# A graph layer on one core: the edge counting moved behind the first group of products, and the zeros moved to another queue

## The chip, the core and the metric

One core of one Trainium2 chip runs the whole program once. The metric is device time in microseconds (us). The kernel before was run three times: median 1249.25 us, from 1248.95 to 1251.52. The engines are TensorE (PE, with its weight loads as PEld), VectorE (DVE), ScalarE (ACT), GpSimd (POOL) and SyncE (SP), which here only issues DMAs.

## The reference, cut to what matters

```python
xn = _layernorm(x)                      # x: 1250 x 1024
# graph layer, twice: 20000 edges (src, dst)
agg  = segment_sum(h[src], dst)         # = A @ h, where A[dst, src] counts edges
mean = agg / max(degree, 1)
out  = h @ W_self + mean @ W_neigh + b  # relu after the first
# linear attention on xn
Q, K, value = elu(xn@Wq+bq)+1, elu(xn@Wk+bk)+1, xn@Wv+bv
V   = Q * sum(K*value) / (Q*sum(K) + 1e-6)
mix = gelu(V @ Wo + bo)
x   = x + out + mix
x   = x + ffn(_layernorm(x))            # quantized feed-forward part, 384 wide
```

## The kernel before, in words

The gather and segment sum are done as a matrix product with a 1250 x 1250 matrix of edge counts, which the kernel builds itself. A key for each edge is worked out on VectorE (`key_r`), written to DRAM (`key_scratch`), and read back broadcast to all partitions (`key_b`, in eight parts of 2500 keys, two buffers; `load_keys(p)` on SyncE, L456 to L461). `cells(p)` on VectorE (L1170 to L1187) counts, for 20 columns of 125 keys each, how often a key occurs in its column (20 instructions on L1179), and works out the cell to write. GpSimd then sends 160 scatters (L594), one for each column of 125 edges, that add counts into two zeroed copies of the matrix in DRAM (`at_scratch`). The two copies take turns, so scatter c waits until scatter c-2 has landed. The copies are zeroed by 12 DMAs from the tile `zeros` (L584). Later SyncE loads both copies back in ten slices (`load_parts(s)`, L503 to L516), and `counts(s)` on VectorE (L1189 to L1197) adds them into the tile `AT`. `load_parts(0)` waits for all 160 scatters.

The first stage on TensorE is 32 products (`product(c)`, L918 to L929): xn, turned so that features lie on partitions, times a 128-column chunk of one of four matrices (Wq, Wk, Wv, W_self0). Four products make a group g, of eight groups. A product is 72 matmuls: each matrix and xn are split into a high and a low float16 part, and three of the four combinations are summed. Even products use one accumulator of three PSUM banks, odd products the other, so product c waits until the result of product c-2 has been read.

ScalarE and VectorE work around it. For each chunk, ScalarE squares it (`norms`, L636 to L652) to find a scale; TensorE sums over partitions (`sums`); VectorE makes the scales (`prepare_scale`); ScalarE writes the high part (`chunk_hi`) and VectorE the low part (`chunk_lo`), which frees the buffer `raw` that the chunk was loaded into. There are four such buffers, filled by SyncE in a fixed order (the ring, `load_ahead`). For product 4g ScalarE reads the accumulator into `Qs` (L754); the K part and V part follow, and the result goes to `VT` (`v_high`, `v_low`). The S part is written to DRAM (`store_s`).

The second stage is eight half products of ten tiles each (`half_product`, L975 to L1006); tile i is 24 matmuls into one of six banks. Tile i waits until the tile i-6 has been read out: for the first twenty that is `mix_out` on VectorE (L1395 to L1401), which adds the result into `x_acc`. VectorE runs `counts(0)` in its round 13, ahead of `mix_out(13)`, and tile 19 needs `mix_out(13)`.

All orders are written out by hand in the code of each engine; the waits are semaphores. Every engine works in order.

Of the kernel before, what the change touches and what calls it, by code (L numbers as in the profile page):

```python
# [13 lines left out]
P = 128  # L14
# [24 lines left out]
def build(nc, x, src, dst, Ws0, Wn0, b0, Ws1, Wn1, b1, Wq, bq, Wk, bk, Wv, bv, Wo, bo, wgate, wup, wdown, out):  # L39
# [3 lines left out]
    KC = D // P  # L43
    NT = 10
    TP = N // NT
    NP = N + 6
    ET, EP = 160, E // 160
# [19 lines left out]
    with ctx:  # L67
# [281 lines left out]
        def landed(eng, r):  # L349
            eng.wait_ge(raw_in[r % NR], 16 * (r // NR + 1))  # L350
# [61 lines left out]
        def _(sp):  # L412
# [54 lines left out]
            load_keys(1)  # L467
            load_ahead(4)
# [5 lines left out]
            for g in range(KC):  # L474
                for p in (2 * g + 2, 2 * g + 3):
                    if p < NPC:
                        load_keys(p)
                load_ahead(6 if g == 0 else 5)
                store_s(g)
# [71 lines left out]
        def _(pool):  # L551
# [26 lines left out]

            pool.wait_ge(zeros_set, 1)
            pool.wait_ge(x_in[NT - 1], 32)  # L580
            landed(pool, at["chunk", 0, 3])
            for b in range(2):
                for h in range(NZ):
                    pool.dma_start(at_scr[b].rearrange("(h p c) o -> h p (c o)", h=NZ, p=P)[h],  # L584
                                   zeros[:, :]).then_inc(zero_out[b], 16)
# [23 lines left out]
        def _(act):  # L609
# [138 lines left out]
            norms(2, (0, 1))  # L748
            for g in range(KC):
                par = g % 2  # L750
                act.wait_ge(xn_done, 4 * g + 1)
# [4 lines left out]
                if g + 1 < KC:  # L756
                    norms(g + 2, range(4) if g > 0 else (2, 3))
# [135 lines left out]
        def _(pe):  # L893
# [50 lines left out]

            pe.wait_ge(key_ok, 1)
            pe.wait_ge(xt_free, NT - 1)
            for h in range(2):
                mm = pe.transpose(bank(6)[:EP, h * EH:(h + 1) * EH], key_r[:, h, :], ident32[:EH, :EH])
            mm.then_inc(key_turned, 1)
# [3 lines left out]
            product(1)  # L953
            for c in range(2, 4 * KC):
                product(c)
                g, i = divmod(c, 4)
                if i == (2 if g == 0 else 1) and g + 1 < KC:
                    sums(g + 2)
                if (g, i) == (KC - 1, 0):
                    w_sums(WO_)  # L960
# [143 lines left out]
        def _(dve):  # L1104
# [122 lines left out]
            dve.wait_ge(key_turned, 1)  # L1227
            steps(dve.tensor_copy(key_c[:, :], bank(6)[:EP, 0:ET]))
            cells(0)
            cells(1)  # L1230
# [120 lines left out]
            for g in range(KC):  # L1351
# [16 lines left out]
                for p in (2 * g + 2, 2 * g + 3):  # L1368
                    if p < NPC:
                        cells(p)  # L1370
# [311 lines left out]
```

## Time and profile before

| what | value |
|---|---|
| median of three runs | 1249.25 us |
| the profiled execution's own time | 1248.95 us |
| its span | 1247.1 us |
| TensorE busy | 1166.7 us (94%) |
| VectorE / ScalarE / GpSimd busy | 55% / 28% / 30% |
| chain that ended last, TensorE's share | 81% |

Times in the rows are from the start of the span. A row of the timeline shows when a run of equal instructions began, how long it took in all, engine, line, operation, tiles, the count, and in brackets how long the engine had been idle and what ended that. Busy shares are averages; what counts is which wait ends last at one place.

### The profile page before, as it was taken

To read this page: it belongs to the slowest core of one execution; us is meant where nothing else is said; L and a number is where in the kernel's file an instruction comes from. 1 tells how busy PE (TensorE), PEld (TensorE's weight loads), DVE (VectorE), ACT (ScalarE), POOL (GpSimd) and SP (SyncE) were. 2 spreads that over 40 slices of the span, in tenths; PEclk is the share of its full clock that TensorE was granted. 3 is DMA by queue.
4 is the path that set the end of the run, shared out by engine and by line. 5 is a ranking of instruction groups with operands and counts; after the bars stand their busy time and mean duration, and the time that the engine had idled before them with its cause. 6 is when DMAs were issued, how large, how long until landed. Compare 5 with 4: busy or idle time off the path is not lost.

```text
span 1247.1 us, 15384 instructions
## 1 busy us (share of the span) xinstructions
PE 1166.7 (94%) x6376; PEld 630.3 (51%) x6376; DVE 681.7 (55%) x1224; ACT 353.7 (28%) x440; POOL 380.3 (30%) x212
## 2 busy tenths in 40 slices
PE   2798999999999999999989999999999999879948
PEld 2554555555555554443434555444444455459824
DVE  6668669647265573317335344665655256652563
ACT  5443342332323333202421122222200022233430
POOL 2048457778768774785000000000000000000000
PEclk9799999999999999999989999999999999979969
DMA  9963563353342439336660235213120220000014
GB/s 291 397 195 75 149 171 53 56 107 42 66 106 18 92 69 338 54 59 229 238 227 1 79 105 163 85 41 129 68 102 17 96 91 1 1 1 1 2 33 132
DMA packets 140718, 130.33 MB, mean 105 GB/s; under 512 B 74892, under 2 KB 114060, under 8 KB 139624
## 3 DMA queue, kind: packets, MB, share of 16 engines
q1 hardware_dynamic: 72072, 116.24, 27.8%
q0 software_dynamic: 68288, 12.98, 8.0%
q8 instruction: 50, 0.82, 0.3%
q14 instruction: 20, 0.16, 0.0%
q10 hardware_dynamic: 288, 0.13, 0.0%
HBM read 101.25 MB, written 27.72 MB: 103 GB/s over the span
## 4 chain that ended last, share of the span: by engine, by line
PE 81%; DVE 7%; DMA 5%; issue 4%; ACT 2%; SPq 0%; POOL 0%; POOLq 0%; DVEq 0%; ACTq 0%
PE ps L993 28%; PE ps L927 26%; PE ps L1055 7%; PE ps L1027 7%; PE ps L1077 7%; PE ps L1097 3%; DMA raw<-in_L_gnn_W_neigh_dram 2%; DVE key_b L1179 2%; DMA raw<-in_L_gnn_W_self_dram 1%; DMA key_b<-key_scratch 1%; DVE whl L1161 1%; PE ps L1043 1%; DVE AT L1195 1%; DMA key_scratch<-key_r 1%; PE ps L972 1%
## 5 line engine op out<-in xcount | busy, mean ns | idle before, releaser
L927 PE MATMUL ps<-xnT,whl 128*128 128x512 f16 (+1 forms) x2304 | 410.8, 341 | 5.3 <-DVE whl L1161 3.8
L594 POOL DMA_INDIRECT at_scratch<-copies,cell x160 | 339.5, 2122 | 180.0 <-issue 88.1
L927 PEld LDWEIGHTS ps<-xnT,whl 128*128 128x128 f16 x2304 | 225.4, 99 | 188.2 <-issue 4.5
L993 PE MATMUL ps<-hb,hT 128*128 128x512 f16 x960 | 209.1, 379 | 1.4 <-DVE hT L1448 1.4
L993 PEld LDWEIGHTS ps<-hb,hT 128*128 128x128 f16 x960 | 93.6, 98 | 112.3 <-DVE hT L1448 1.8
L576 POOL PARTITION_ALL_REDUCE ag_fw<-am_fw x9 | 3.2, 354 | 369.7 <-DVE am_fw L1315 369.7
L993 PE MATMUL ps<-hb,xnT 128*128 128x512 f16 x480 | 107.9, 388 | 2.5 <-DVE hb L1302 2.5
L993 PE MATMUL ps<-hb,VT 128*128 128x512 f16 x480 | 104.1, 379 | 1.7 <-ACT S_b L713 1.5
L1055 PE MATMUL ps<-P,AT 125*128 125x512 f16 x400 | 87.8, 379 | 0.0
L1077 PE MATMUL ps<-codeT,w 128*128 128x250 f16 x600 | 70.7, 282 | 15.2 <-issue 10.0
L1027 PE MATMUL ps<-AT,P 125*128 125x512 f16 (+1 forms) x480 | 84.7, 339 | 0.0
L993 PEld LDWEIGHTS ps<-hb,xnT 128*128 128x128 f16 x480 | 47.9, 100 | 61.6 <-issue 4.8
L993 PEld LDWEIGHTS ps<-hb,VT 128*128 128x128 f16 x480 | 46.8, 98 | 58.4 <-ACT S_b L713 1.9
L572 POOL PARTITION_ALL_REDUCE ag<-am x5 | 1.8, 351 | 235.1 <-DVE am L1542 235.1
L1077 PEld LDWEIGHTS ps<-codeT,w 128*128 128x128 f16 x600 | 60.7, 101 | 24.4 <-issue 10.2
L1415 DVE SCALAR_TENSOR_TENSOR P<-ps,P 125x512 f16<-125x512 f32 x40 | 27.4, 686 | 75.0 <-ACT P L796 74.7
L1027 PEld LDWEIGHTS ps<-AT,P 125*128 125x128 f16 x480 | 46.7, 98 | 37.6
L1055 PEld LDWEIGHTS ps<-P,AT 125*128 125x128 f16 x400 | 39.2, 98 | 45.3
L661 ACT ACTIVATE whl<-raw,sc 128x1024 f16<-128x1024 f32 x32 | 35.0, 1138 | 91.1 <-DVE inv L1149 91.1
L1097 PE MATMUL ps<-w,o 128*128 128x512 f16 (+1 forms) x180 | 41.8, 397 | 16.9 <-DVE o L1638 16.9
L1179 DVE SCALAR_TENSOR_TENSOR key_b<-key_b,key_c,once 125x125 f32<-125x125 f32 x160 | 43.9, 343 | 8.0 <-DMA key_b<-key_scratch 8.0
L796 ACT ACTIVATE P<-ps 125x512 f16<-125x512 f32 x40 | 23.5, 591 | 82.8 <-PE ps L993 82.8
(219 smaller groups left out, 1129.8 us busy)
## 6 DMA issues: line engine op xcount, KB each, us to landing
raw<-in_L_gnn_W_neigh_dram SPq DMA_DIRECT2D x32, 512.0 KB, 6.0
parts<-at_scratch SPq DMA_DIRECT2D x20, 625.0 KB, 4.9
raw<-in_L_gnn_W_self_dram SPq DMA_DIRECT2D x24, 512.0 KB, 5.3
at_scratch<-zeros POOLq DMA_DIRECT2D x12, 1020.0 KB, 17.2
key_b<-key_scratch SPq DMA_DIRECT2D x8, 1250.0 KB, 11.5
raw<-in_L_mix_Wo_dram SPq DMA_DIRECT2D x16, 512.0 KB, 3.9
x_all<-in_x_dram SPq DMA_DIRECT2D x9, 512.0 KB
x_acc<-in_x_dram SPq DMA_DIRECT2D x9, 512.0 KB
```

Of the source, the lines that this page charges most:

```text
L594: pool.indirect_dma_start(out=at_scr[c % 2][:, :], out_offset=bass.IndirectOffsetOnAxis(ap=cell[:, c:c + 1], axis=0), in_=copies[:, c:c + ...
L661: act.activation(whl[:, i, 0, :, :].rearrange("p k n -> p (k n)"), raw[:, at["chunk", g, i] % NR, :], ACT.Copy, scale=sc[:, g % 2, i:i + 1 ...
L796: act.activation(P16[:TP, t, 0, h * HD:(h + 1) * HD], half_bank(i)[:TP, :], ACT.Copy, scale=scale).then_inc(p_hi, 1)
L927: mm = pe.matmul(acc_of(c)[:, a:b], whl[:, i, wp, k, :], xnT[:, k, ap, a:b], start=(k == 0 and wp == 0 and ap == 0), stop=(k == KC - 1 and ...
L972: mm = pe.transpose(ps16[:, o:o + P], fw16[:, part, k, :], ident16[:, :])
L993: mm = pe.matmul(half_bank(i), stationary[:, k, ap, t * TP:t * TP + P], hb[:, n % 2, k, wp, :], start=(k == 0 and wp == 0 and ap == 0), st ...
L1027: mm = pe.matmul(acc(par)[:, a:b], P16[:TP, s, part, bass.ts(g, P)], AT[:TP, s, a:b], start=(s == 0 and part == 0), stop=(s == NT - 1 and ...
L1055: mm = pe.matmul(ag1_banks(t, h), AT[:TP, s, t * TP:t * TP + P], P16[:TP, s, part, h * HD:(h + 1) * HD], start=(s == 0 and part == 0), sto ...
L1077: mm = pe.matmul(acc(n % 2)[:, b * 512:b * 512 + hi - lo], w9(IC + IC * m + b, wp, slice(k * P, (k + 1) * P)), codeT[:, k, ap, lo:hi], sta ...
L1097: mm = pe.matmul(bank(i % 6)[:wide, :], o16[:, k, ap, t * TP:t * TP + wide], w9(k, wp, slice(c * HD, (c + 1) * HD)), start=(k == 0 and wp ...
L1179: last = dve.scalar_tensor_tensor(keys, keys, key_c[:, c:c + 1], once[:, :], ALU.is_equal, ALU.mult, accum_out=copies[:, c:c + 1])
L1415: dve.scalar_tensor_tensor(P16[:TP, t, 1, at_p], half_bank(i)[:TP, :], scale, P16[:TP, t, 0, at_p], ALU.mult, ALU.subtract).then_inc(mm_fr ...
```

## The change

The zeroing DMAs are issued by SyncE behind the first two key loads and ahead of the four chunk loads of group 1, instead of by GpSimd behind the last loads of the start. The key loads of a group stand behind that group's weight loads and store. ScalarE squares all four chunks of the next group ahead of reading the accumulator of product 4g. TensorE turns the keys behind product 1 instead of ahead of product 0. VectorE works out the cells of sets 0 and 1 at the end of group 0, sets 2 and 3 at the end of group 1, and so on, up to group 3, instead of sets 0 and 1 ahead of the first scales and the rest in groups 0 to 2.

```diff
--- before.py
+++ after.py
@@ -465,6 +465,11 @@
             sp.wait_ge(key_out, 16)
             load_keys(0)
             load_keys(1)
+            sp.wait_ge(zeros_set, 1)
+            for b in range(2):
+                for h in range(NZ):
+                    sp.dma_start(at_scr[b].rearrange("(h p c) o -> h p (c o)", h=NZ, p=P)[h],
+                                 zeros[:, :]).then_inc(zero_out[b], 16)
             load_ahead(4)
 
             def store_s(g):
@@ -472,11 +477,11 @@
                 sp.dma_start(s_scr[g * P:(g + 1) * P, :], (S_a, S_b)[g % 2][:, :]).then_inc(s_out[g % 2], 16)
 
             for g in range(KC):
+                load_ahead(6 if g == 0 else 5)
+                store_s(g)
                 for p in (2 * g + 2, 2 * g + 3):
                     if p < NPC:
                         load_keys(p)
-                load_ahead(6 if g == 0 else 5)
-                store_s(g)
 
             sp.wait_ge(xn_done, 4 * KC)
             for t in range(4):
@@ -575,14 +580,6 @@
                 pool.wait_ge(fw_max, j + 1)
                 pool.partition_all_reduce(ag_fw[:, j:j + 1], am_fw[:, j:j + 1], P, ABSMAX).then_inc(fw_all, 1)
 
-
-            pool.wait_ge(zeros_set, 1)
-            pool.wait_ge(x_in[NT - 1], 32)
-            landed(pool, at["chunk", 0, 3])
-            for b in range(2):
-                for h in range(NZ):
-                    pool.dma_start(at_scr[b].rearrange("(h p c) o -> h p (c o)", h=NZ, p=P)[h],
-                                   zeros[:, :]).then_inc(zero_out[b], 16)
 
             for c in range(ET):
                 if c % CPP == 0:
@@ -745,16 +742,15 @@
             norms(1, (2, 3, 4, 5))
             chunk_hi(0, 2)
             chunk_hi(0, 3)
-            norms(2, (0, 1))
             for g in range(KC):
                 par = g % 2
+                if g + 1 < KC:
+                    norms(g + 2, range(4))
                 act.wait_ge(xn_done, 4 * g + 1)
                 if g > 0:
                     act.wait_ge(v_lo, g)
                 act.activation(Qs[:, :], acc_of(4 * g)[:, 0:N], ACT.Identity,
                                bias=bias[:, BQ, g:g + 1], scale=inv[:, par, 0:1]).then_inc(xn_free[0], 1)
-                if g + 1 < KC:
-                    norms(g + 2, range(4) if g > 0 else (2, 3))
                 act.wait_ge(q_min, g + 1)
                 act.activation(T[:, 1, :], T[:, 1, :], ACT.Exp).then_inc(q_exp, 1)
                 if g + 1 == KC:
@@ -941,16 +937,15 @@
             sums(0)
             for t in range(4, NT):
                 turn_xn(t)
-
-            pe.wait_ge(key_ok, 1)
-            pe.wait_ge(xt_free, NT - 1)
-            for h in range(2):
-                mm = pe.transpose(bank(6)[:EP, h * EH:(h + 1) * EH], key_r[:, h, :], ident32[:EH, :EH])
-            mm.then_inc(key_turned, 1)
             pe.wait_ge(xt_free, NT)
             product(0)
             sums(1)
             product(1)
+
+            pe.wait_ge(key_ok, 1)
+            for h in range(2):
+                mm = pe.transpose(bank(6)[:EP, h * EH:(h + 1) * EH], key_r[:, h, :], ident32[:EH, :EH])
+            mm.then_inc(key_turned, 1)
             for c in range(2, 4 * KC):
                 product(c)
                 g, i = divmod(c, 4)
@@ -1224,10 +1219,6 @@
             x_scale(3)
             for t in range(6, NT):
                 turned_lo(t)
-            dve.wait_ge(key_turned, 1)
-            steps(dve.tensor_copy(key_c[:, :], bank(6)[:EP, 0:ET]))
-            cells(0)
-            cells(1)
             prepare_scale(1)
             for i in (2, 3):
                 chunk_lo(0, i)
@@ -1365,9 +1356,12 @@
                     chunk_lo(g + 1, 1)
                     chunk_lo(g + 1, 2)
                 v_low(g)
-                for p in (2 * g + 2, 2 * g + 3):
-                    if p < NPC:
-                        cells(p)
+                if g == 0:
+                    dve.wait_ge(key_turned, 1)
+                    steps(dve.tensor_copy(key_c[:, :], bank(6)[:EP, 0:ET]))
+                if 2 * g < NPC:
+                    cells(2 * g)
+                    cells(2 * g + 1)
                 if g + 1 < KC:
                     chunk_lo(g + 1, 3)
                 else:
```

On SyncE, behind the write of the keys: `key_b` are the key loads, `raw` the chunks of group 1, `raw<-in_L_mix_Wo_dram` the first loads of the next group. Before:

```order
L464 DMA key_scratch<-key_r 80x2x125
L460 DMA key_b<-key_scratch 128x2500 x2
L422 DMA raw<-in_L_mix_Wq_dram 128x8x128
L422 DMA raw<-in_L_mix_Wk_dram 128x8x128
L422 DMA raw<-in_L_mix_Wv_dram 128x8x128
L422 DMA raw<-in_L_gnn_W_self_dram 128x8x128
L460 DMA key_b<-key_scratch 128x2500 x2
L425 DMA raw<-in_L_mix_Wo_dram 128x1024 x2
```

and changed:

```order
L464 DMA key_scratch<-key_r 80x2x125
L460 DMA key_b<-key_scratch 128x2500 x2
L471 DMA at_scratch<-zeros 128x2040 x12
L422 DMA raw<-in_L_mix_Wq_dram 128x8x128
L422 DMA raw<-in_L_mix_Wk_dram 128x8x128
L422 DMA raw<-in_L_mix_Wv_dram 128x8x128
L422 DMA raw<-in_L_gnn_W_self_dram 128x8x128
L425 DMA raw<-in_L_mix_Wo_dram 128x1024 x2
```

Twelve DMAs have come in ahead of the four chunk loads, and the second pair of key loads has gone from behind them.

On VectorE, the first cells (`key_c` is the copy of the turned keys, the next five rows are one set of cells). Before they stand right behind the last parts of xn:

```order
L1167 TENSOR_TENSOR xnT<-ps,xnT 128x8x125 x4
L1228 COPY key_c<-ps 125x160
L1179 SCALAR_TENSOR_TENSOR key_b,copies<-key_b,key_c,once 125x125 x20
L1184 TENSOR_SCALAR again<-copies 125x20
L1185 TENSOR_SCALAR spare<-key_c,spare_c 125x20
L1186 TENSOR_TENSOR spare<-spare,again 125x20
L1187 TENSOR_TENSOR cell<-spare,key_c 125x20
```

and changed, behind `v_low(0)`, which is the row of `VT`:

```order
L1156 SCALAR_TENSOR_TENSOR whl<-raw,sc,whl 128x1024 x3
L1261 TENSOR_TENSOR VT<-Qs,VT 128x1250
L1361 COPY key_c<-ps 125x160
L1174 SCALAR_TENSOR_TENSOR key_b,copies<-key_b,key_c,once 125x125 x20
L1179 TENSOR_SCALAR again<-copies 125x20
L1180 TENSOR_SCALAR spare<-key_c,spare_c 125x20
L1181 TENSOR_TENSOR spare<-spare,again 125x20
L1182 TENSOR_TENSOR cell<-spare,key_c 125x20
```

The first cells have moved behind all of group 0's work on VectorE.

On ScalarE, around the reading of product 0 (`Qs`); `squared,nq` are the squares. Before:

```order
L661 ACTIVATE whl<-raw,sc 128x1024 x2
L643 ACTIVATE squared,nq<-raw 128x1024 x2
L754 ACTIVATE Qs<-ps,bias,inv 128x1250
L643 ACTIVATE squared,nq<-raw 128x1024 x2
L759 ACT_TABLE_LOAD
L759 ACTIVATE T<-T 128x1250
```

and changed:

```order
L658 ACTIVATE whl<-raw,sc 128x1024 x2
L640 ACTIVATE squared,nq<-raw 128x1024 x4
L752 ACTIVATE Qs<-ps,bias,inv 128x1250
L755 ACT_TABLE_LOAD
L755 ACTIVATE T<-T 128x1250
```

Two squares, of chunks (1,2) and (1,3), have moved ahead of `Qs`.

## Rows read from the trace of the kernel before

**Rows 1.** The page, busy time of TensorE: us, share of the span, instructions.

```profile
PE 1166.7 (94%) x6376; PEld 630.3 (51%) x6376; DVE 681.7 (55%) x1224; ACT 353.7 (28%) x440; POOL 380.3 (30%) x212
```

**Rows 2.** Timeline of TensorE: start us, us, engine, line, operation, tiles, count.

```profile
74.22 12.84 PE L927 MATMUL ps<-xnT,whl 128*128 128x512 f16 x72 [0.63 <-ACT Qs L754]
...
103.73 27.22 PE L927 MATMUL ps<-xnT,whl 128*128 128x512 f16 x144 [3.84 <-DVE whl L1161]
...
131.63 50.88 PE L927 MATMUL ps<-xnT,whl 128*128 128x512 f16 x288
...
562.79 5.35 PE L993 MATMUL ps<-hb,VT 128*128 128x512 f16 x24 [0.19 <-DVE x_acc L1400]
```

**Rows 3.** Timeline of VectorE at the first slice of the counts.

```profile
560.01 1.46 DVE L1195 TENSOR_TENSOR AT<-parts 128x1250 f16<-128x1250 f32 x1 [21.93 <-DMA parts<-at_scratch]
...
562.05 0.68 DVE L1400 TENSOR_TENSOR x_acc<-ps,x_acc 125x512 f32<-125x512 f32 x1
```

**Rows 4.** Timeline of SyncE ahead of the loads of the counts.

```profile
498.43 1.93 SPq L429 DMA_DIRECT2D raw<-in_L_gnn_W_neigh_dram  x2
554.39 0.81 SPq L514 DMA_DIRECT2D parts<-at_scratch  x2
```

**Rows 5.** Timeline of GpSimd, scatters: the first, seventeenth, eighteenth, two after waits, the last.

```profile
61.89 2.15 POOL L594 DMA_INDIRECT at_scratch<-copies,cell  x1 [29.09 <-issue]
...
117.38 1.98 POOL L594 DMA_INDIRECT at_scratch<-copies,cell  x1 [0.30 <-issue]
119.87 3.04 POOL L594 DMA_INDIRECT at_scratch<-copies,cell  x1 [0.51 <-issue]
...
187.44 2.36 POOL L594 DMA_INDIRECT at_scratch<-copies,cell  x1 [9.92 <-DMA at_scratch<-copies,cell]
...
231.26 2.40 POOL L594 DMA_INDIRECT at_scratch<-copies,cell  x1 [3.59 <-DMA at_scratch<-copies,cell]
...
550.38 2.00 POOL L594 DMA_INDIRECT at_scratch<-copies,cell  x1 [0.30 <-issue]
```

**Rows 6.** Timeline of VectorE: key copy, first and second set of cells, low part of V.

```profile
46.26 0.31 DVE L1228 COPY key_c<-ps 125x160 f32<-125x160 f32 x1
54.60 0.35 DVE L1179 SCALAR_TENSOR_TENSOR key_b<-key_b,key_c,once 125x125 f32<-125x125 f32 x1 [8.04 <-DMA key_b<-key_scratch]
...
60.78 0.34 DVE L1179 SCALAR_TENSOR_TENSOR key_b<-key_b,key_c,once 125x125 f32<-125x125 f32 x1
...
105.98 1.45 DVE L1270 TENSOR_TENSOR VT<-Qs,VT 128x1250 f16<-128x1250 f32 x1
```

**Rows 7.** DMA: a stretch with little but zeros; issues; pieces of the chain.

```profile
28.00:34.00 6.00, 4.80 (x10) 0.50 1.00 378
...
at_scratch<-zeros POOLq DMA_DIRECT2D x12, 1020.0 KB, 17.2
...
w_scratch<-wst SPq DMA_DIRECT2D x9, 512.0 KB, 2.9
...
34.01 8.21 DMA key_scratch<-key_r
42.24 12.23 DMA key_b<-key_scratch
```

**Rows 8.** Timeline of ScalarE: product 0's accumulator, last square, table load, exponential.

```profile
72.68 1.39 ACT L754 ACTIVATE Qs<-ps,bias,inv 128x1250 f32<-128x1250 f32 x1
...
77.32 1.06 ACT L643 ACTIVATE squared<-raw 128x1024 f16<-128x1024 f32 x1 [0.90 <-DMA raw<-in_L_gnn_W_self_dram]
...
78.49 1.28 ACT L759 ACT_TABLE_LOAD   x1
79.79 1.25 ACT L759 ACTIVATE T<-T 128x1250 f32<-128x1250 f32 x1
```

**Rows 9.** Stretches of GpSimd: from:to, us, POOL busy (count), PEclk, DMA share, GB/s.

```profile
60.00:118.00 58.00, 33.83 (x17) 0.97 0.53 150
...
505.00:552.50 47.50, 39.84 (x21) 1.00 0.18 2
```

## Prediction

> **What bounds the kernel now.** The page's first part comes first: TensorE is busy 94% of the span [rows 1], so a change counts only by the gaps it opens or closes there. The timeline of TensorE gives the rhythm: a product (72 matmuls, one 128-column chunk of one matrix) takes 50.88 / 4 = 12.72 us at full clock, four make a group. The last row ahead of the steady rhythm holds two products, 27.22 us instead of 25.44: after 3.84 us idle TensorE ran for a while at the lower clock, which cost 1.78 us [rows 2].
>
> The decisive reading is much later. TensorE's tile 19 of the eighty half-product tiles starts at 562.79, after 0.19 us of waiting for VectorE's x_acc at 562.05 [rows 2, 3]. VectorE had stood idle 21.93 us before its first addition of `parts` at 560.01 [rows 3]; it waited for the loads that SyncE issued at 554.39. SyncE had issued nothing since 500.4 [rows 4]: it waited for the last scatter, started by GpSimd at 550.38 [rows 5]. So the chain of scatters ends just when TensorE runs out of PSUM banks. Its slack is zero: each us by which the last scatter comes later than TensorE itself comes later is a us of stall.
>
> **The change part by part.**
>
> *The scatters begin later.* Before, the first two sets of cells are worked out while the first products run: VectorE starts at 54.60 and the second set at 60.78, 6.18 us a set [rows 6]. The changed kernel does them after `v_low(0)`, which ended at 105.98 + 1.45 = 107.43 [rows 6]. In a set's time GpSimd can't do its 20 scatters (46 us even at its best pace), so only the first set's time matters. If everything ahead of it stayed: 107.4 + 0.3 (copy of key_c) + 6.2 + 1.0 (in the trace the first scatter began at 61.89, 1.0 us after the first cells) = 115.0.
>
> *The zeros go through SyncE's queue, ahead of four weight loads.* 12 transfers of 1020 KB are 12.53 MB; while they had the queues nearly to themselves the rate was 378 GB/s [rows 7], so 33.1 us. They now follow the key loads. The key write took 8.21 us among the zeros; without them I take 3 us, as the store of `wst` (2.9) [rows 7]: keys out at 37.0. The two key loads (2.56 MB) took 12.23 us among the zeros [rows 7]; alone about 6.5, to 43.5; zeros to 76.6; then chunks (1,0) to (1,3), 2.10 MB, 5.6 us: the last has landed at about 82.2. Before it was squared from 77.32 [rows 8]. If the zeros do not hold the loads up, they land earlier than before, since chunks (0,2) and (0,3) are freed some 6 us earlier without the cells in between, at about 70.
>
> The Trainium skill ("DMA: Bandwidth & Descriptors", Queues, rings and completion order) says that a DMA engine takes the descriptors of one queue in ring order and alternates only between queues; by that the four loads wait out all zeros, as in my 82.2. The Trainium skill's own front page ("Trainium Kernel Development and Optimization", Key Constraints) says that choosing another issuing engine only saves issue time; by that the move would be free and the landing would be about 70. The trace bears on it only so far, that two queues did share: the key loads moved, slowly, between the zeros.
>
> *All four squares stand ahead of the activation that frees the first accumulator.* Before, Qs ran at 72.68 and was done at 74.07, and product 2 began at 74.22; the last two squares came after it [rows 2, 8]. Now Qs waits for the last square: 82.2 + 1.3 + 1.4 = 84.9. Product 2 then starts 10.7 us late, and the 11.3 us gap behind product 1 costs the lower clock, 1.78. The exponential, 79.79 before, comes at 84.9 + 0.8 (minimum) + 1.3 (table load, 78.49 in the trace) = 87.0, which is 7.2 us late [rows 8]; the rest of VectorE's chain follows it. Product 4 then finds its weights ready at 103.7 + 7.2 = 110.9, and product 3 ends at 84.9 + 25.4 + 1.8 = 112.1, so the old 3.84 us gap and its 1.78 us are gone. Net for TensorE: 112.1 - (103.73 + 1.78) = +6.6 us. In the next groups the same order puts Qs's 1.4 us behind squares whose loads come late; I take 2 us in all. All this lies before tile 19 and, by the next step, is swallowed there. The other end of this step: with loads at 70, exp comes at 70 + 1.3 + 1.4 + 0.8 + 1.3 = 74.8, 5.0 us earlier than before, and product 2 has no gap.
>
> *The first scatter* therefore starts at 115.0 + 7.2 = 122.2 (bounds: 110 with loads at 70, 125 if the zeros run 10% slower).
>
> *When the last scatter comes.* Seventeen scatters began before 118, the last of them at 117.38; the eighteenth began at 119.87 and the last (160th) at 550.38 [rows 5, 9]. The traffic of loads and stores that slows them comes in the same order as before, so I put the new first one on the old eighteenth: 122.2 - 119.87 = 2.3 us later, which puts the 143rd at 552.7. The other 17 run while SyncE is silent, at the pace of the old end: 21 scatters in 47.5 us [rows 9], and 1.99 + 0.30 = 2.29 us in the rows; 17 x 2.29 = 38.9 us. And one more pair of key loads falls into the run of scatters (three instead of two after 118): beside one of them GpSimd waited 9.92 us, in the group without keys 3.59 [rows 5], so 6.3. Last scatter: 550.4 + 2.3 + 38.9 + 6.3 = 597.9, 47.5 us late. Bounds: 110 and no price for the keys gives -9.9 + 38.9 = 29.0; 125 and twice that price gives 56.6.
>
> *What follows.* From the scatters' end on, the order of SyncE, VectorE and TensorE is unchanged, so tile 19 moves from 562.79 to about 610. TensorE, some 9 us late, reaches it at about 572 and stands some 38 us. The old 0.19 us is in that. Coming out of the stall it runs at the lower clock again (1.78), but tile 20 waited anyway for weights loaded behind `parts`, so this hides, and the lower clock after that second wait may be spared; I take nothing for either.
>
> *What costs nothing:* the key transposes between products 1 and 2 (two small matmuls) lie in the gap; the key_c copy is counted; the squares for later groups do the same work in another order; GpSimd loses 12 issues that nobody waited for.
>
> **Sum.** Against the profiled execution's own 1248.95 us (span 1247.1; the median of the three runs is 1249.25): 1248.95 + 47.5 - 0.2 = 1296.3. Since every mishap in the front part is already swallowed and the lower clock after tile 20's wait may be spared, I say 1295.
>
> **Rivals.**
> *The scatters run at their own best pace.* If 160 of them took 2.29 us each, they would end at 122 + 366 = 488, before anyone asks, and only the front part counts: 1248.95 + 6.6 + 2 = 1257. The Trainium skill's fit for a DMA from GpSimd ("DMA: Bandwidth & Descriptors", Anatomy of one DMA) is an estimate of 2.0 us and hardly more for 500 bytes; with two in flight that would never slow GpSimd, and gives this rival. Against it: in the trace the 142 steps from the eighteenth to the last took 430.5 us, 3.03 each, with waits for landings up to 9.92. Chance 0.06.
>
> *Faster.* Decided by two things: the four loads land by 72 and the scatters run at their best pace. Then exp comes 5.0 us earlier, and product 4 starts at 73.6 + 25.4 = 99.0 (product 1 ends at about 73.6) without gap or lower clock, against 105.5: 6.5 us gained, 1242. For it: the cells, 12.4 us of VectorE, leave the path of chunk (0,2). Against it: the pace above; with the measured pace even this case ends 29 us slower, at 1278. Chance 0.03.
>
> *The scatters end still later.* Their waits are the most random thing in the trace; two more gaps of 10 us give 1315. Chance 0.08.
>
> *TensorE hardly waits,* since some other consumer comes late first and front losses and gains cancel: 0.02.
>
> **How the numbers follow.** Forecast 0.81, 1295 us. Its bounds are 1248.95 + 29.0 = 1278 and 1248.95 + 56.6 = 1306; the other cases hold 0.19, so the range is 1277 to 1307, as these bounds make it. A difference under 0.2% is what measurement of this kernel can't tell from none. Faster 0.03, same 0.02, slower 0.95.
>
> **What would show it.** First scatter near 122; Qs of group 0 after four squares, near 84; product 2 near 85; no gap before product 4; 160th scatter near 598; VectorE idle some 60 us before its first addition of `parts`; TensorE idle some 38 us before tile 19, waiting for x_acc. I am wrong if the scatters end before 570, or if TensorE's wait at tile 19 is under 20 us.

## The result, and the profile after

The changed kernel took 1297.12 us (median of 4 runs, 1296.07 to 1301.79), the kernel before 1250.25 (4 runs, 1248.95 to 1251.52). The ratio is 1.038, with a 95% interval from 1.035 to 1.041: slower by some 47 us. The profiled execution of the changed kernel took 1292.26 us (span 1290.4), 43.3 us over the one before and 4.9 under its own median; the differences of rows below are against that 43.3.

The page of the changed kernel: busy time of TensorE, VectorE, ScalarE and GpSimd, then the shares of the chain that ended last.

```profile
PE 1165.9 (90%) x6376; PEld 630.2 (49%) x6376; DVE 685.1 (53%) x1224; ACT 353.5 (27%) x440; POOL 370.3 (29%) x200
...
PE 45%; DMA 17%; issue 14%; POOL 13%; DVE 5%; SPq 3%; ACT 2%; POOLq 0%; DVEq 0%; ACTq 0%
```

TensorE does the same 1166 us of work as in [rows 1], in a longer span. The chain says where the rest is: before, 81% of it was TensorE; now TensorE has 45%, and DMA, "issue" and GpSimd, which is what a run of scatters looks like, have 44% together.

TensorE's idle time, grouped by what ended it (us in all, times, longest):

```profile
PE ps L988 <- DVE x_acc L1394: 32.6, 1, 32.6
...
PE ps L923 <- ACT Qs L752: 15.5, 5, 11.1
...
PE ps L912 <- ACT raw L694: 6.8, 1, 6.8
```

Timeline of TensorE in the changed kernel (start us, us, engine, line, operation, tiles, count, idle before and its releaser):

```profile
85.92 14.18 PE L923 MATMUL ps<-xnT,whl 128*128 128x512 f16 x72 [11.13 <-ACT Qs L752]
...
100.09 38.20 PE L923 MATMUL ps<-xnT,whl 128*128 128x512 f16 x216
...
139.46 50.88 PE L923 MATMUL ps<-xnT,whl 128*128 128x512 f16 x288 [1.03 <-ACT Qs L752]
...
476.43 51.97 PE L988 MATMUL ps<-hb,VT 128*128 128x512 f16 x240 [1.49 <-ACT S_b L710]
...
607.81 6.87 PE L988 MATMUL ps<-hb,VT 128*128 128x512 f16 x24 [32.64 <-DVE x_acc L1394]
...
619.57 48.09 PE L988 MATMUL ps<-hb,xnT 128*128 128x512 f16 x222 [1.01 <-DVE hb L1293]
...
674.43 0.60 PE L912 MATMUL ps<-mw,ones 128*128 128x8 f32 x2 [6.77 <-ACT raw L694]
```

The single stall that counts stands before tile 19, at 607.81 instead of 562.79 [rows 2]: 45.0 us late, 32.64 of it idle and the other 12.6 lost earlier. The same distance, 45.0, holds at tile 20 (574.54 before). Behind it the order is the old one, and the distance is 43.3 at the end.

VectorE and SyncE at that point, in the changed kernel:

```profile
605.03 1.46 DVE L1190 TENSOR_TENSOR AT<-parts 128x1250 f16<-128x1250 f32 x1 [54.38 <-DMA parts<-at_scratch]
...
607.07 0.68 DVE L1394 TENSOR_TENSOR x_acc<-ps,x_acc 125x512 f32<-125x512 f32 x1
```

```profile
511.38 1.93 SPq L429 DMA_DIRECT2D raw<-in_L_gnn_W_neigh_dram  x2
599.20 0.81 SPq L519 DMA_DIRECT2D parts<-at_scratch  x2
```

SyncE is silent from 513.3 to 599.20, VectorE waits 54.38 us for `parts`, and TensorE for VectorE. What SyncE waits for is the row of the last scatter. GpSimd's timeline, the first scatter, the two with the longest idle time ahead of them, the last:

```profile
122.39 2.32 POOL L591 DMA_INDIRECT at_scratch<-copies,cell  x1 [106.98 <-issue]
...
198.21 2.14 POOL L591 DMA_INDIRECT at_scratch<-copies,cell  x1 [10.94 <-DMA at_scratch<-copies,cell]
...
253.03 2.19 POOL L591 DMA_INDIRECT at_scratch<-copies,cell  x1 [12.45 <-issue]
...
595.49 1.99 POOL L591 DMA_INDIRECT at_scratch<-copies,cell  x1 [0.30 <-issue]
```

The first scatter is 60.5 us later than in [rows 5] (61.89), the last 45.1. The front part, on SyncE, on ScalarE, and in one stretch of the windows (from:to, us, TensorE busy and so on, clock, DMA share, GB/s):

```profile
33.56 0.35 SPq L464 DMA_DIRECT2D key_scratch<-key_r  x1
35.30 0.82 SPq L460 DMA_DIRECT2D key_b<-key_scratch  x2
36.16 16.35 SPq L471 DMA_DIRECT2D at_scratch<-zeros  x12
...
54.72 17.69 SPq L422 DMA_DIRECT2D raw<-in_L_mix_Wk_dram  x1
```

```profile
78.15 1.06 ACT L640 ACTIVATE squared<-raw 128x1024 f16<-128x1024 f32 x1 [12.74 <-DMA raw<-in_L_mix_Wq_dram]
...
83.20 1.06 ACT L640 ACTIVATE squared<-raw 128x1024 f16<-128x1024 f32 x1 [0.40 <-DMA raw<-in_L_gnn_W_self_dram]
...
84.39 1.39 ACT L752 ACTIVATE Qs<-ps,bias,inv 128x1250 f32<-128x1250 f32 x1
...
87.09 1.24 ACT L755 ACTIVATE T<-T 128x1250 f32<-128x1250 f32 x1
```

```profile
55.00:70.00 15.00, 15.00 (x88) 8.38 (x87) 4.31 (x15) 2.19 (x2) 0.00 (x0) 1.00 1.01 417
```

The zeros fill the DMA engines (share 1.01, 417 GB/s), and the load of chunk (1,1) needs 17.69 us only to be issued behind them (11.67 in the kernel before). They also start later: SyncE issues them from 36.16 on, behind the write of the keys, where GpSimd began at 26.16.

### The profile page after: what moved, and what is told of

It is laid out like the page before. It is cut to its first block, busy times and chain, and to the rows that moved or that the text cites. A ratio compares the mean times of both kernels' runs of the same rounds, so it can differ in the third digit from the quotient of the medians.

```text
span 1290.4 us, 15376 instructions
## 1 busy us (share of the span) xinstructions
PE 1165.9 (90%) x6376; PEld 630.2 (49%) x6376; DVE 685.1 (53%) x1224; ACT 353.5 (27%) x440; POOL 370.3 (29%) x200
## 4 chain that ended last, share of the span: by engine, by line
PE 45%; DMA 17%; issue 14%; POOL 13%; DVE 5%; SPq 3%; ACT 2%; POOLq 0%; DVEq 0%; ACTq 0%
PE ps L988 20%; DMA at_scratch<-copies,cell 14%; POOL at_scratch L591 13%; PE ps L1050 7%; PE ps L1022 7%; PE ps L1072 6%; PE ps L1092 3%; DMA raw<-in_L_gnn_W_neigh_dram 2%; SPq L422 2%; SPq L471 1%; DMA parts<-at_scratch 1%; PE ps L1038 1%; DVE AT L1190 1%; PE ps L967 1%; DMA raw<-in_L_gnn_W_self_dram 1%
## 5 line engine op out<-in xcount | busy, mean ns | idle before, releaser
L923 PE MATMUL ps<-xnT,whl 128*128 128x512 f16 (+1 forms) x2304 | 410.9, 341 | 17.8 <-ACT Qs L752 15.5
L1072 PEld LDWEIGHTS ps<-codeT,w 128*128 128x128 f16 x600 | 60.0, 100 | 23.7 <-issue 10.2
L640 ACT ACTIVATE squared<-raw 128x1024 f16<-128x1024 f32 x32 | 33.8, 1056 | 86.2 <-DMA raw<-in_L_mix_Wv_dram 47.0
L1232 DVE TENSOR_SCALAR T<-Qs 128x1250 f32<-128x1250 f32 x8 | 6.5, 812 | 87.5 <-ACT Qs L752 87.5
```

Of the source, the lines that this page charges most:

```text
L640: ins = act.activation(squared[:, :], raw[:, r % NR, :], ACT.Square, accum_out=nq[:, g % 2, i:i + 1])
L923: mm = pe.matmul(acc_of(c)[:, a:b], whl[:, i, wp, k, :], xnT[:, k, ap, a:b], start=(k == 0 and wp == 0 and ap == 0), stop=(k == KC - 1 and ...
L1072: mm = pe.matmul(acc(n % 2)[:, b * 512:b * 512 + hi - lo], w9(IC + IC * m + b, wp, slice(k * P, (k + 1) * P)), codeT[:, k, ap, lo:hi], sta ...
```

## The experiments

All times are medians, beside the kernel before on the same chip: 1246.08 us for e1 to e4, 1245.41 for e5 to e8, 1245.37 for e9 to e12. The "end of scatters" is the start of the 160th.

### Which part of the change costs the time: e1 and e2

e1 is the kernel before with the cells, the key transposes and the key loads moved, and nothing else (the transposes and the copy of `key_c` are left out of this cut):

```diff
-for p in (2 * g + 2, 2 * g + 3): load_keys(p)
 load_ahead(6 if g == 0 else 5)
 store_s(g)
+for p in (2 * g + 2, 2 * g + 3): load_keys(p)
...
-cells(0)
-cells(1)
 prepare_scale(1)
...
 v_low(g)
-for p in (2 * g + 2, 2 * g + 3): cells(p)
+cells(2 * g)
+cells(2 * g + 1)
```

> The kernel before with one part of the change alone: the first cells, the key transposes and the key loads stand late, the zeros stay on GpSimd and ScalarE's order stays. Theory A (the time is set by when the last of 160 scatters ends, and that by when the first cells are ready): the exponential of group 0 comes about 4 us earlier than before, so the first scatter starts near 111 instead of 122.4, and everything behind the scatters' end follows: about 1285 us, TensorE waits 30 to 40 us at tile 19. Theory B (the front part pays: zeros ahead of loads and squares ahead of Qs): this kernel has neither, so about 1245 to 1252 us.

Measured: 1286.93 us, ratio 1.034 (1.030 to 1.037), 40.9 us slower. Timeline of TensorE, then of GpSimd:

```profile
459.42 51.97 PE L992 MATMUL ps<-hb,VT 128*128 128x512 f16 x240 [1.49 <-ACT S_b L713]
...
602.13 8.12 PE L992 MATMUL ps<-hb,VT 128*128 128x512 f16 x24 [43.98 <-DVE x_acc L1398]
```

```profile
111.33 2.15 POOL L594 DMA_INDIRECT at_scratch<-copies,cell  x1 [79.08 <-issue]
```

Here the front part gains 4.4 us (459.42 against 463.87), and the kernel still loses 41: the scatters start at 111.33, end at 590.03 (39.7 late), and TensorE stands 43.98 us at tile 19. The later cells, with the key work that goes with them, do it alone.

e2 is the changed kernel with exactly these pieces put back, so that only the zeros' new queue and the four squares remain.

> The changed kernel with the cells, key transposes and key loads put back to where they were; zeros on SyncE and all four squares ahead of Qs stay. Theory A: the scatters start near 77, when the zeros have landed, some 10 us later than before, and end near 562; TensorE reaches tile 19 some 12 us later than before by its own front waits, so nearly all of the 47 us is gone: about 1259 us (1254 to 1264). Theory B: the front part is all there, so about 1290 to 1297 us.

Measured: 1255.60 us, ratio 1.008 (1.004 to 1.011). Timeline of TensorE, then of GpSimd:

```profile
86.04 15.62 PE L923 MATMUL ps<-xnT,whl 128*128 128x512 f16 x72 [12.07 <-ACT Qs L752]
...
476.19 51.97 PE L989 MATMUL ps<-hb,VT 128*128 128x512 f16 x240 [1.49 <-ACT S_b L710]
...
638.81 0.60 PE L912 MATMUL ps<-mw,ones 128*128 128x8 f32 x2 [6.68 <-ACT raw L694]
```

```profile
77.45 2.00 POOL L591 DMA_INDIRECT at_scratch<-copies,cell  x1 [12.71 <-DMA at_scratch<-copies,cell]
```

The front part is as late as in the full change (476.19), TensorE has no wait at tile 19, and it is 9.5 us slower. Its scatters end at 560.17, 9.8 late, and tile 30 is 9.8 late with them (638.81 against 629.00). The second scatter began at 77.45 instead of 69.07, after 12.71 us of waiting for the first, which landed only when the zeros had.

### Is it the scatters: e3 and e4

The changed kernel (e3) and the kernel before (e4), each without the last 40 of the 160 scatters, so that 5000 of the 20000 edges are not counted:

```diff
-for c in range(ET):
+for c in range(120):
...
-sp.wait_ge(scattered[b], 16 * (ET // 2))
+sp.wait_ge(scattered[b], 16 * 60)
```

> The changed kernel with the last 40 of the 160 scatters left out, so that 5000 of the 20000 edges are not counted. Theory A: the scatters end near 500 and the stall at tile 19 (32.6 us) is gone; what is left over the kernel before is the front part, 12.6 us at the first half-product tile, less what SyncE's loads behind the parts cost both kernels at tiles 20 and 30: about 1254 us (1250 to 1263). Theory B: 1290 us or more.

> The kernel before with the last 40 of the 160 scatters left out, so that 5000 of the 20000 edges are not counted. Theory A (the kernel before has no slack at tile 19, and the waits of 2.5 us at tile 20, with its spell at the lower clock, and of 4.7 us at tile 30 come from the same late end of the scatters): about 1241 us. Rival: it was TensorE's own time there, and the scatters' end cost nothing yet: 1250 us, no change.

Measured: e3 1249.81 us, ratio 1.004 (1.002 to 1.006); e4 1236.75, ratio 0.994 (0.991 to 0.996). The 47 us have shrunk to the distance between these two, 13.1 us. That is the front part, when nothing swallows it: in e3 the first half-product tile comes at 477.64, in e4 at 464.10, 13.5 later. And the kernel before itself waits for its scatters: without the last 40 it is 9.3 us faster, and its timeline of TensorE has no wait left at tiles 19, 20 and 30:

```profile
516.05 51.96 PE L993 MATMUL ps<-hb,VT 128*128 128x512 f16 x240
...
567.85 51.96 PE L993 MATMUL ps<-hb,xnT 128*128 128x512 f16 x240
619.65 0.28 PE L916 MATMUL ps<-mw,ones 128*128 128x8 f32 x2
```

### The small parts by themselves: e5 and e6

e5 is the kernel before with ScalarE's four squares ahead of `Qs`:

```diff
-norms(2, (0, 1))
 for g in range(KC):
+    if g + 1 < KC: norms(g + 2, range(4))
     act.activation(Qs, ...)
-    if g + 1 < KC: norms(g + 2, range(4) if g > 0 else (2, 3))
```

> The kernel before with ScalarE's new order alone (four squares ahead of Qs). Theory A: the first scatter and the scatters' end stay (562.8 at tile 19); Qs of group 0 ends at 79.9 behind the last load instead of 74.1, product 2 starts 6 us late and at the lower clock, but the old gap ahead of product 4 goes; with some 1 us in each of groups 1 to 4 TensorE reaches its tiles about 6 us late, of which the waits at tiles 19, 20 and 30 of the kernel before can swallow most: 0 to 3 us slower than the kernel before. Rival: the front part is paid in full, 6 us slower.

Measured: 1247.19 us, ratio 1.002 (1.000 to 1.004): 1.8 us slower, which the interval can't tell from none. Product 2 waits 6.25 us and the first half-product tile is 7.6 late (471.48). This is swallowed nearly whole by the wait for the scatters.

e6 is the kernel before with the zeros issued by SyncE ahead of the chunk loads, instead of by GpSimd.

> The kernel before with the zeros on SyncE's queue alone. Theory A: the second scatter waits for the zeros until 77 instead of 69, so the scatters' end and all behind it come 7 to 9 us later; the two squares that stand ahead of Qs also wait for loads that now land near 78, so TensorE is some 8 us late too, and the later of the two counts, not their sum: 6 to 10 us slower. Rival (the issuing queue does not matter): within 1 us of the kernel before.

Measured: 1255.66 us, ratio 1.008 (1.006 to 1.011). Timelines of ScalarE, TensorE and GpSimd:

```profile
77.75 1.06 ACT L640 ACTIVATE squared<-raw 128x1024 f16<-128x1024 f32 x1 [13.34 <-DMA raw<-in_L_mix_Wq_dram]
```

```profile
82.33 15.09 PE L924 MATMUL ps<-xnT,whl 128*128 128x512 f16 x72 [8.78 <-ACT Qs L751]
...
580.85 49.78 PE L990 MATMUL ps<-hb,xnT 128*128 128x512 f16 x222 [3.49 <-DVE hb L1299]
```

```profile
76.98 2.00 POOL L591 DMA_INDIRECT at_scratch<-copies,cell  x1 [12.73 <-DMA at_scratch<-copies,cell]
```

The chunk loads and the scatters both come out from behind the zeros at about 77. In the kernel before, the first of these squares ran at 70.33 and the second scatter at 69.07. But e6 changes two things at once, the queue of the zeros and their start, since on SyncE they stand behind the write of the keys. Timelines of the kernel before and of e6, then the same stretch of the windows in both:

```profile
26.16 6.64 POOL L584 DMA_DIRECT2D at_scratch<-zeros  x12 [10.34 <-DMA raw<-in_L_gnn_W_self_dram]
...
35.85 16.21 SPq L471 DMA_DIRECT2D at_scratch<-zeros  x12
```

```profile
28.00:36.00 8.00, 2.21 (x11) 2.21 (x12) 7.52 (x16) 3.37 (x5) 4.80 (x10) 0.50 1.00 382
...
28.00:36.00 8.00, 3.05 (x16) 3.03 (x16) 7.49 (x17) 3.67 (x5) 0.00 (x0) 0.52 0.06 14
```

The zeros start 9.7 us later, and from 28 to 36 the DMA engines move 382 GB/s in the kernel before and 14 in e6. That hole of 8 us is long enough to be the whole delay of 7.4 to 7.9. The rule of the Trainium skill ("DMA: Bandwidth & Descriptors", Queues, rings and completion order), that an engine takes the descriptors of a ring in order, fits the loads that come only at 77.75. The sentence of "Trainium Kernel Development and Optimization" (the Trainium skill, Key Constraints), that issuing from several engines concurrently only saves the sequencer's issue time, isn't refuted here either: the first two loads took 25.6 and 25.2 us from issue to landing in e6, and 25.2 and 25.5 in the kernel before, where the zeros were on another queue. In e1, which leaves the zeros on GpSimd's queue, the first square waits for its load too and runs at 68.16; in the changed kernel it runs at 78.15, 10.0 us later, which is about what the zeros start later. No run gives the zeros a new queue with their old start, so which of the two delays the loads stays open. The medians differ by 10.2 us, the two profiled executions by 6.8 (1255.72 and 1248.95), and of these 6.3 are there at tile 20 (580.85 against 574.54) and 4.8 at the end of the scatters (555.16). Why the medians are 3.5 us further apart than the traces is open; the kernel before's traced execution was that much above its median on this chip.

### Can the wait be moved: e7 to e12

If the stall is only the wait at tile 19, three tiles' more patience should take it away. e7 is the changed kernel with the counts' slices three tiles later, the degrees too, and a tile's loads issued ahead of the slice's:

```diff
-PART_TILE = {13 + 2 * s: s ...}
+PART_TILE = {16 + 2 * s: s ...}
-DEG_TILE = 33
+DEG_TILE = 36
...
-load_parts(...)
 after_tile(n, t)
+load_parts(...)
```

> The changed kernel with the slices of the counts loaded and added three tiles later (tiles 16, 18 ... 34 instead of 13, 15 ... 31, the degrees at 36 instead of 33), and each weight load ahead of the slice's. The scatters are as they are. Theory A: tile 22 instead of tile 19 needs the scatters' end, so three tiles of 5.2 us are done in the stall: 15.6 us less than the changed kernel, and a few us more since the weights for tiles 20 and 30 come sooner: 1276 to 1280 us. Rival (something else behind the scatters paces the program, such as the chain of slices): no gain or less than 5 us.

Measured: 1294.24 us, ratio 1.039 (1.036 to 1.042). No gain in the time; my theory asked for 15 us or more. Timeline of TensorE:

```profile
619.83 44.32 PE L988 MATMUL ps<-hb,xnT 128*128 128x512 f16 x192 [27.09 <-DVE x_acc L1394]
668.31 0.59 PE L912 MATMUL ps<-mw,ones 128*128 128x8 f32 x2 [4.16 <-ACT raw L694]
```

The stall is now at tile 22 and 5.5 us shorter, tile 30 is reached at 668.31 instead of 674.43 in the changed kernel, and then a wait that wasn't there before appears, 4.53 us for the degrees (`dinvb`). In this execution the scatters also ended 5.9 us later (601.38): 2.0 of that was there at the 124th scatter (509.08 against 507.05), and the rest came where SyncE now issues four of the tiles' loads ahead of the slices instead of two. And its first slice took 7.38 us instead of 1.46.

e8 starts from the kernel before: only set 0's cells stay early, the others come one set later, with their key loads moved behind a group's weight loads and store (left out of this cut), and the slices are three tiles later as in e7:

```diff
-cells(0); cells(1)
+cells(0)
...
-for p in (2*g+2, 2*g+3): cells(p)
+for p in (2*g+1, 2*g+2): cells(p)
```

> The kernel before with three edits: only set 0 of the cells is worked out early and the others one set later than before, so that chunks (0,2) and (0,3) are ready 6 us sooner; the slices of the counts three tiles later, as in the run before this; zeros and ScalarE's order as before. Theory A: the gap ahead of product 4 with its spell at the lower clock goes (4.5 us, as the run with the cells alone late showed at the first tile), the scatters end where they did, with 11 us of slack now, and the 9.3 us that leaving out 40 scatters gained come without leaving any out: 12 to 15 us faster than the kernel before. Rival: slices that come later push the degrees and the means against the end of the stage, and the gain is under 5 us.

Measured: 1242.79 us, ratio 0.999 (0.997 to 1.001). I had expected 12 to 15 us. TensorE's timeline has no wait at tiles 19 and 20, but:

```profile
618.38 0.60 PE L918 MATMUL ps<-mw,ones 128*128 128x8 f32 x2 [3.48 <-ACT raw L699]
683.05 2.25 PE L1017 MATMUL ps<-ident,dinvb 1*125 1x1 f32 x10 [4.53 <-DVE dinvb L1430]
```

And VectorE's first slice addition, beside GpSimd's own additions:

```profile
560.39 8.05 DVE L1197 TENSOR_TENSOR AT<-parts 128x1250 f16<-128x1250 f32 x1 [9.05 <-DMA parts<-at_scratch]
```

```profile
552.45 14.66 POOL L604 TENSOR_TENSOR x_acc<-x_acc,b_b 125x1024 f32<-125x1024 f32 x6
```

The addition took 8.05 us instead of 1.46 [rows 3]. The four that follow take e8 apart. e9 has only the front part of e8 (set 0 alone early, and the key loads moved):

> The kernel before with one edit: only set 0 of the cells early, the others one set later. TensorE reaches its first tile 4.4 us earlier, as in the earlier run with this edit. Theory A: the scatters end where they did, so the 4.4 us turn into wait at tile 19: within 1 us of the kernel before. Rival (front gains count in full): 4.4 us faster.

Measured: 1245.41 us, ratio 0.999 (0.998 to 1.001), as expected. TensorE's first half-product tile is 2.4 us earlier (461.45), and it waits at tile 30, which comes 78.4 us after the start of the last scatter (547.10), as in the kernel before (78.6):

```profile
625.45 0.60 PE L918 MATMUL ps<-mw,ones 128*128 128x8 f32 x2 [6.14 <-ACT raw L699]
```

e10 has only the slices, two tiles later:

> The kernel before with one edit: slices of the counts two tiles later (15 to 33, degrees at 35). Theory A: tile 21 needs the scatters' end, 10.4 us of slack, so the waits at tiles 19 and 20 with the lower clock behind them (4.5 us) go, and the wait at tile 30 shrinks; the degrees keep just enough room ahead of the means, since three tiles later overran it by 4.5 us of 15.5: 4 to 7 us faster. Rival: GpSimd's additions to x_acc, five by then instead of three, hold up VectorE's first slice as in the run with three tiles and eat the gain: within 1 us.

Measured: 1244.36 us, ratio 0.999 (0.997 to 1.001). I had expected 4 to 7 us and there is 1, within the interval, as the rival had it; the first slice took 5.64 us. The waits at tiles 19 and 20 (0.19 and 2.52 before) are gone, and the one at tile 30 grew by 2.1:

```profile
626.97 0.60 PE L916 MATMUL ps<-mw,ones 128*128 128x8 f32 x2 [6.76 <-ACT raw L697]
```

e11 has both, with the slices two tiles later:

> Both edits of the two runs before this. Theory A: front gain and slack add up: 8 to 11 us faster than the kernel before. Rival: the later slices leave no room once TensorE is earlier, 4 to 6 us faster.

Measured: 1243.27 us, ratio 0.998 (0.996 to 0.999). Some 2 to 3 us faster, a third of what I expected. Its first slice took 5.53 us. e12 adds that GpSimd begins its additions behind the first slice:

```diff
 pool.wait_ge(b1_in, 16)
+pool.wait_ge(at_ok, 1)
 for t in range(NT):
```

> The run before this with GpSimd's additions to x_acc started only after the first slice has been added. Theory C (VectorE's slice took 8.05 us instead of 1.46 because GpSimd was adding at the same time): the first slice takes 1.5 us, and the chain of slices starts some 4 us earlier; 0 to 3 us faster than the run before this. Rival (the slice was slow for another reason): it stays at 4 us or more.

Measured: 1241.17 us, ratio 0.997 (0.995 to 0.999), the lowest median of the versions that count all edges, 4.2 us under the kernel before. VectorE and GpSimd:

```profile
560.67 1.46 DVE L1198 TENSOR_TENSOR AT<-parts 128x1250 f16<-128x1250 f32 x1 [15.73 <-DMA parts<-at_scratch]
```

```profile
562.27 28.64 POOL L605 TENSOR_TENSOR x_acc<-x_acc,b_b 125x1024 f32<-125x1024 f32 x10 [9.06 <-issue]
```

With GpSimd out of the way the slice is back at 1.46 us. That settles what stretched it. How much of the time it was worth is not settled: the intervals of e11 and e12 overlap, and in the traces e12 is even the slower one (1244.14 against 1239.53), with its scatters' end at 551.22 against 545.93 and 8.88 us of waiting at tile 30.

**What these six show together.** The wait for the scatters is not one wait, but the head of a chain. SyncE issues the load of a slice when the buffer of the one before it is free, and the weight loads of the tiles stand behind it in its order. In the changed kernel SyncE issues the first three pairs of `parts` at 599.20, 606.52 and 613.92, 7.3 and 7.4 us apart, with a tile's load behind each. So after the scatters' end TensorE runs at this chain's pace up to tile 30, where it waits for the last delayed weights (`raw`). The distances in the traces say the same, measured from the start of the last scatter to tile 30, and to the first product behind the degrees (L1027 in the kernel before):

| slices | runs | last scatter | to tile 30 | to the product |
|---|---|---|---|---|
| as before | before, changed, e1, e2, e5, e6, e9 | 547.10 to 595.49 | 77.7 to 80.5 | 138.5 to 141.2 |
| two tiles later | e10, e11, e12 | 545.93 to 551.35 | 73.7 to 75.6 | 134.0 to 136.4 |
| three tiles later, a tile's load first | e7, e8 | 601.38, 550.65 | 66.9, 67.7 | 133.5, 134.6 |

In the first row the last scatter moves by 48 us and TensorE's first tile by 17 (459.42 to 476.43), and the distances move by 3. Later slices gain some 4 us (two tiles) or 11 (three) up to tile 30, but only some 3 to 6 behind the degrees. And e11 and e12, which are alike up to the last scatter, start it 5.3 us apart, so a gain of that size is hard to see in single traces. What frees the wait is an earlier end of the scatters (e4, 9.3 us, no wait at any of these tiles). That the chain sets the pace was read from these rows; no run changed the order of SyncE's loads behind the slices by itself.

## Why the prediction was right, and where its steps missed

The mechanism was that of the forecast, and the time lay 2 us from it (1295 said, 1297.12 measured; against the profiled execution, 1292.26, it lay 3 above). Part of this closeness is luck: several terms were off, and errors in opposite directions cancelled.

- **The zeros hold up the loads, and `Qs` waits for four squares:** held. Squares at 78.15 to 83.20, `Qs` at 84.39 (84.9 is what I had for its end; it ended at 85.78), product 2 waits 11.13 (said 11.3), exponential at 87.09 (said 87.0), no gap before product 4, which follows at 100.09 without a pause. The exponential was on time though `Qs` ended 0.9 late, since its table load (85.80) did not wait for the minimum. Two inner errors cancelled: the key write took 1.7 us, from 33.56 to the loads' issue at 35.30, where I took 3; and the 17.2 MB behind it took 47.8 us, to 83.1, where I had 45.2 (360 GB/s on the mean, in spite of 417 in the stretch above; I took 378). The last load landed at about 83, with 82.2 said. Whether the queue's order or the zeros' later start holds the loads up is left open by e6.
- **The first scatter near 122.2:** 122.39. That this is exact is luck. e1 parts the terms: without the zeros' and the squares' move it started at 111.33, where I had 115.0, so the cells' new place cost 3.7 less than I said, and the other two moves cost 11.1 where I had 7.2. The 115.0 took all that stands ahead of the cells to stay where it was; with the cells gone from there, `v_low(0)` begins at 102.32 in e1, 3.7 earlier than the 105.98 of [rows 6].
- **Scatters to the 143rd:** it began at 555.90, where I had 552.7 plus 6.3 for the keys, 559.0. The start was 2.5 late instead of 2.3. Read this way, one more pair of key loads cost 3.0 us, half of my 6.3, and this is the term of the sum that was mis-sized in this trace. But the same reading (from the first scatter to the 143rd, against 430.5 us in the kernel before) gives 8.6 us in e1, which has three pairs there too; so its size is known only to some us. The longest waits near key loads were 10.94 and 12.45 in the changed kernel and 7.87 and 9.92 in the kernel before, and no run tells what decides their length.
- **The last 17 scatters while SyncE is silent:** 595.49 - 555.90 = 39.6 us, 2.33 each (said 38.9). This is the largest term, and it stood; other traces have 39.6 to 41.9 for these 17. Together: 45.1 us late instead of 47.5. e1, where the end is 39.7 late and the time 40.9 longer, shows that this end carries over one to one.
- **The front part:** missed, and it had no effect. I had TensorE 9 us late at tile 19; it was 12.6 (476.43 against 463.87). At the end of product 5 it was nearly as worked out, 6.6 said and 7.3 measured (138.29 against 130.95). In the later groups I had 2 us for the squares ahead of `Qs`; the groups' waits are 15.5 - 11.1 = 4.4 us in four, and the first tile is 5.2 later than product 5 was. e3 against e4 shows it bare: 13.1 us of time where nothing swallows it. Had the scatters been faster, the rival at 1257 would have been too low for that.
- **Idle times:** VectorE waited 54.38 us (said 60), TensorE 32.64 (said 38). Both follow from the two terms above: the end 2.4 sooner, TensorE 3.6 later.
- **What is given back behind the stall:** I put the lower clock after the waits at nothing and rounded down by 1.3. The distance is 45.0 at tiles 19 and 20 and 45.9 ahead of the second product of the codes (1157.69 against 1111.84). That product then takes 6.63 us instead of 8.22, and the last stage, which begins 44.0 late (1245.01 against 1201.04), 41.10 instead of 41.78: so 43.3 remain. These are stages that the change doesn't touch, where TensorE runs part of the time at the lower of its two clocks (the granted clock was 0.63 of full speed in that product before and 0.79 in the changed kernel); how long it does differs between the two executions, and no run tells why.
- **"Its slack is zero":** right in direction, too simple. e4 shows that the kernel before already waited some 9 us for its scatters in three places (0.19, 2.52 and 4.68 us at tiles 19, 20 and 30, 7.4 together; the rest I put down to the lower clock behind them). I named the first and left the last out; so I expected in e7, e8, e10 and e11 that moving the slices would free what only an earlier end of the scatters frees.

**The rivals.** The scatters at their own best pace (1257) is refuted by 595.49 for the last one. Even from 122.39, 473.1 us for 159 steps is 2.98 each. The estimate of the Trainium skill ("DMA: Bandwidth & Descriptors", Anatomy of one DMA), by which they would never wait, agrees only with the quiet stretch of 2.33. The faster case needed loads landed by 72; in the changed kernel the last landed at 83.1. The later end (1315) did not come: the run of waits was shorter, not longer. That TensorE hardly waits is refuted by its 32.64 us.

## What to carry to other kernels

A long run of small serial transfers off the critical path has a deadline: look up who waits for its last one, and how idle the waiter is, before you move its first. A delay of the waiter is swallowed as long as the run ends later still, and a delay of the run is paid in full, so the two must be costed apart, and the cheap test is to shorten the run. When a wait is the head of a chain, moving its consumer later moves the wait; ask which load stands behind it in the queue.

## What the runs showed of the hardware that I had not expected

- VectorE's addition of two float32 operands in SBUF, a slice, took 5.5 to 8.05 us beside GpSimd's float32 additions (2.4 us each in the burst), against 1.46 without them. e12 shows it: moving GpSimd's burst behind the slice gives 1.46 again. In e7, e8, e10 and e11 the slice ended 1.3 us after GpSimd's burst did (568.44 and 567.11 in e8). The Trainium skill ("SBUF — State Buffer", SBUF: two separate sides) says that the two share a pair of ports, which one holds for a whole instruction; the trace agrees. In e8 two more of GpSimd's additions began while VectorE waited, so VectorE was passed over twice. It is not always so: in e12 the second slice took only 1.76 us in the middle of a burst.
- The write of the keys took 8.21 us among zeros [rows 7] and 1.7 without them.
- With nearly nothing beside them, the zeroing transfers ran at 417 GB/s from SyncE (55 to 70 in the changed kernel) and at 378 from GpSimd's queue (28 to 34 in the kernel before), one stretch each. They held up the issue of one load behind them for 17.69 us.
